# A hybrid transformer layer on eight cores: another order, layout and precision for the scores of the first attention

## The chip, the cores and the metric

The kernel runs on all 8 cores of one Trainium2 chip, one sequence of 256 tokens per core; the cores exchange nothing. The metric is the device time in microseconds of the slowest core. Instructions run on five engines: TensorE (PE, with PEld for its weight loads), VectorE (DVE), ScalarE (ACT), GpSimd (POOL) and SyncE (SP, here only DMA issues).

## The reference

Per sequence (x is 256 x 128, fp32) four blocks follow each other, each with a layer norm and a residual: attention A, a mixture of experts, attention B (one causal head), and the experts again. Only attention A is touched:

```
kv = x @ Wkv ; k, v = kv[:, :64], kv[:, 64:]           # one key/value head for all 16 query heads
q  = layer_norm(x) * gamma @ Wq                        # 16 heads of 64
k, v = [2 null keys ; k], [2 null values ; v]          # 258 keys
q = l2norm(q) * q_scale ; k = l2norm(k) * k_scale
sim = 8 * q @ k^T ; causal, the first 64 tokens see each other
out = softmax(sim) @ v ; x += out @ Wout
```

## The kernel before, in words

The 258 keys are cut in three blocks: block 0 holds the 2 null keys and tokens 0 to 125, block 1 the next 128, block 2 the last 2. The 16 heads are worked as 4 quads (g = 0 to 3) of 2 pairs (c = 0 to 7). For each quad:

- `project_queries(g)` (L884): two fp32 products of 256 columns into a PSUM bank. ScalarE squares them (`query_square`, L759; for quad 1 with eight accumulating instructions), VectorE sums (`query_sums`, L482) and floors (`query_squares`, L487), GpSimd raises to the power -1/2 (`query_norms`, L314), VectorE scales (`queries_scaled`, L495), TensorE turns (`transpose_queries`, L907).
- The turned queries are split in a rounded part by ScalarE (`query_rounded`, L770) and a rest by VectorE (`query_rests`, L501), stacked on 128 rows in fp32r. The keys get the same treatment (L777, L509). Keys leave PSUM by copies (`keys`, L452).
- `sims(j)` (L923): scores, keys on the partitions, by two fp32r products of about 508 columns (rounded keys, rest keys). The 13 score jobs stand in `JOBS` (L65): for each quad two "wide" ones (block 0, one per pair) and one "late" (block 1), then "ends" for the last tokens and block 2. `JOB_BANKS` spreads them over five PSUM banks.
- ScalarE takes the exponential of each job (`exps`, L782), GpSimd then zeroes what the mask forbids (`mask`, L319): two `affine_select` for a wide job, one for a late one.
- `weigh(g)` (L959): 24 fp32 products of 65 columns, two at a time on column halves of the array (48 records); VectorE divides (`heads_normed`, L515), TensorE turns (`transpose_heads`, L985), VectorE copies (`heads_take`, L524), and `project_out` (L1013) applies Wout.

All order is written out by hand. Each engine runs its own list strictly in order and waits on semaphores: VectorE's at L549 to L586, ScalarE's at L796 to L810, GpSimd's at L339 to L350, TensorE's at L1028 to L1093. TensorE also runs `spin`, products on zeros, where it would otherwise stand idle. SyncE loads x, three quarters of Wq, then, once those are there, `late` (weights for the later blocks), `wout` and `sdn`; GpSimd issues the load of `half` (832 KB) at L340; SyncE cuts `wdn_wide` from it afterwards. `gate_sums` (L1058), a product on `late`, stands in TensorE's list ahead of the first turned queries. What follows attention A (from L1095) is the same in both kernels but for names of banks.

Of the kernel before, what the change touches and what calls it, by code (L numbers as in the profile page):

```python
# [6 lines left out]
P = 128  # L7
# [17 lines left out]
EXP_ROOM = 80.0  # L25
KEYS0 = P - NULLS
# [40 lines left out]
JOB_BANKS = [1, 0, 4, 1, 0, 2, 3, 1, 0, 2, 3, 1, 0]  # L67
RING = 4
SUMMED_BY_ACT = 1
# [5 lines left out]
SPINS_STATS, SPINS_CENTRE, SPINS_TURNED, SPINS_APART = 2, 3, 6, (4, 8, 5)  # L75
SPINS_SIMS, SPINS_LATE = 4, 14
# [12 lines left out]
def hybrid_layer(nc, x_in, head_in, kvw_in, wq_in, wout_in, late_in, half_in, sdn_in, out):  # L89
    ctx = ExitStack()  # L90
    with ctx:
# [6 lines left out]
        def sem(name):  # L98
# [11 lines left out]
        s_act_sums, s_floor, s_var_psum, s_key_var, s_key_floor, s_key_rstd, s_values = [  # L110
            sem(n) for n in ("act_sums", "floor", "var_psum", "key_var", "key_floor", "key_rstd", "values")]
        s_xaT_psum, s_xaT, s_xgT = sem("xaT_psum"), sem("xaT"), sem("xgT")
        s_qk_scale, s_shift_chain, s_shift = sem("qk_scale"), sem("shift_chain"), sem("shift")
        s_kv_psum, s_kv, s_ksq, s_kss_raw, s_kss, s_krn, s_kn = [
            sem(n) for n in ("kv_psum", "kv", "ksq", "kss_raw", "kss", "krn", "kn")]
        s_kT_psum, s_k_hi, s_k_lo = sem("kT_psum"), sem("k_hi"), sem("k_lo")
        s_q_psum, s_qsq, s_ss_raw, s_ss, s_rn, s_qn, s_qT_psum, s_q_hi, s_q_lo = [
            sem(n) for n in ("q_psum", "qsq", "ss_raw", "ss", "rn", "qn", "qT_psum", "q_hi", "q_lo")]
# [75 lines left out]
        kv = sb("kv", [P, BLOCKS, 2 * DH])  # L194
# [5 lines left out]
        k_hi = sb("k_hi", [P, BLOCKS, P], F32R)  # L200
        k_lo = sb("k_lo", [P, BLOCKS, P], F32R)
# [5 lines left out]
        q2 = sb("q2", [P, PAIRS, 2, SEQ], F32R)  # L207
# [41 lines left out]
        ring = [bank(f"ring{i}") for i in range(RING)]  # L249
# [3 lines left out]
        ends_out = yb[0:HEADS * ENDS, 0:VW]  # L253
# [3 lines left out]
        job_banks = ring + [tr]  # L257
        y_banks = [(ring[2][:, 0:P], ring[3][:, 0:P])] + [(tr[:, 0:P], yb[:, 0:P])] * 3
        unit_banks = [two[:, 0], two[:, 1], ring[3][:], ring[2][:], ring[1][:], ring[0][:]]
        shared_banks = [ring[1][:, 0:SEQ], ring[0][:, 0:SEQ]]  # L260
        q_banks = [two[:, 0], two[:, 1], ring[2][:], ring[3][:]]
# [27 lines left out]
        def _(pool):  # L289
# [8 lines left out]
            nc.gpsimd.memset(biased[:, :, EXPERTS:], LARGEST).then_inc(s_consts, 1)  # L298

# [14 lines left out]
            def query_norms(g):  # L314
                pool.wait_ge(s_ss, g + 1)
# [3 lines left out]
            def mask(j):  # L319
                job = JOBS[j]  # L320
                pool.wait_ge(s_exp, j + 1)
# [67 lines left out]
        def _(dve):  # L389
# [38 lines left out]
            ts(floor[:], mv[:, :, 1], L2_FLOOR2 * (1 + LN_EPS), L2_FLOOR2 * LN_EPS ** 2, ALU.mult, ALU.add).then_inc(s_floor, 1)  # L428
            dve.wait_ge(s_ld_head, 16)
# [3 lines left out]
            dve.wait_ge(s_xaT_psum, 2)  # L433
            dve.wait_ge(s_consts, 2)
            nc.vector.tensor_copy(xaT[:, NULLS:NULLS + SEQ], ring[3][:, 0:SEQ]).then_inc(s_xaT, 1)

# [5 lines left out]
            ts(shift[:], bound_max[:, 1:2], 0.0, None, ALU.min).then_inc(s_shift, 1)  # L442

            def key_vars():

                dve.wait_ge(s_var_psum, 1)
                dve.wait_ge(s_ld_kvw, 16)
                tt(key_var[:], yb[:, 0:BLOCKS], field(kvw, KVW_AT, "key_eps"), ALU.add).then_inc(s_key_var, 1)
                dve.wait_ge(s_key_var, 1)
                ts(key_floor[:], key_var[:], L2_FLOOR2, None, ALU.mult).then_inc(s_key_floor, 1)  # L450

            def keys():  # L452
                dve.wait_ge(s_kv_psum, 1)
                got = ring[1][:, 0:3 * P].rearrange("p (b d) -> p b d", b=BLOCKS)
                nc.vector.tensor_copy(kv[:, 1:], got[:, 1:]).then_inc(s_kv, 1)
                tt(kv[:, 0], got[:, 0], field(kvw, KVW_AT, "nullpad"), ALU.add).then_inc(s_kv, 1)
                dve.wait_ge(s_kv, 2)
                k = kv[:, :, 0:DH]
                tt(ksq[:], k, k, ALU.mult).then_inc(s_ksq, 1)
                dve.wait_ge(s_ksq, 1)  # L460
                nc.vector.tensor_reduce(kss[:, 0], ksq[:], AX.X, ALU.add).then_inc(s_kss_raw, 1)
                key_vars()
                dve.wait_ge(s_kss_raw, 1)
                dve.wait_ge(s_key_floor, 1)
                tt(kss[:, 1], kss[:, 0], key_floor[:], ALU.max).then_inc(s_kss, 1)

            def values():
                dve.wait_ge(s_key_rstd, 1)
                dve.wait_ge(s_consts, 3)
                tt(vals[:, :, 0:DH], kv[:, :, DH:], key_rstd[:].unsqueeze(2).to_broadcast([P, BLOCKS, DH]),  # L470
                   ALU.mult).then_inc(s_values, 1)

            def keys_scaled():
                dve.wait_ge(s_krn, 1)
                k = kv[:, :, 0:DH].unsqueeze(2).to_broadcast([P, BLOCKS, 2, DH])
                r = krn[:].unsqueeze(2).unsqueeze(3).to_broadcast([P, BLOCKS, 2, DH])
                tt(kn[:], k, r, ALU.mult).then_inc(s_kn, 1)

            def quads_summed(g):
                return g + 1 if g < SUMMED_BY_ACT else g  # L480

            def query_sums(g):  # L482
                dve.wait_ge(s_qsq, quads_summed(g))
# [3 lines left out]
            def query_squares(g):  # L487
                if g == SUMMED_BY_ACT:
                    dve.wait_ge(s_act_sums, 1)
                else:  # L490
                    dve.wait_ge(s_ss_raw, quads_summed(g))
# [3 lines left out]
            def queries_scaled(g):  # L495
                dve.wait_ge(s_rn, g + 1)
# [3 lines left out]

            def query_rests(g):  # L501
                src = (tr, yb)[g % 2][:].rearrange("p (j q) -> p j q", j=2)
                for s in range(2):
                    dve.wait_ge(s_q_hi, 2 * g + s + 1)
                    own, other = slice(s * DH, s * DH + DH), slice(DH - s * DH, 2 * DH - s * DH)
                    last = tt(q2[other, 2 * g:2 * g + 2, s, :], src[own], q2[own, 2 * g:2 * g + 2, s, :].bitcast(F32), ALU.subtract)  # L506
                last.then_inc(s_q_lo, 1)

            def key_rests():  # L509
                dve.wait_ge(s_k_hi, 1)  # L510
                dve.wait_ge(s_qk_scale, 1)
                nc.vector.scalar_tensor_tensor(k_lo[:], ring[0][:, 0:3 * P].rearrange("p (b k) -> p b k", b=BLOCKS), qk_scale[:],  # L512
                                               k_hi[:].bitcast(F32), op0=ALU.mult, op1=ALU.subtract).then_inc(s_k_lo, 1)
# [10 lines left out]
            def heads_take(g):  # L524
                dve.wait_ge(s_oT_psum, g + 1)
                nc.vector.tensor_copy(oT[:, 2 * g:2 * g + 2, 0:MAIN],  # L526
                                      tr[:, 0:2 * MAIN].rearrange("p (j q) -> p j q", j=2)).then_inc(s_oT, 1)

            def last_heads_take():
                for t, at, n in ((0, 0, KEYS0), (1, KEYS0, P)):  # L530
                    dve.wait_ge(s_oT_psum, QUADS + t)
                    nc.vector.tensor_copy(oT[:, 2 * QUADS - 2:, at:at + n],
                                          (tr, yb)[t][:, 0:2 * P].rearrange("p (j q) -> p j q", j=2)[:, :, 0:n]).then_inc(s_oT, 1)
# [8 lines left out]
            def ends_take():  # L542
                dve.wait_ge(s_oT_ends_psum, 1)
                n = PAIRS * ENDS
                for h in range(2):
                    nc.vector.tensor_copy(oT[h * DH:h * DH + DH, :, MAIN:],
                                          ring[0][0:DH, h * n:h * n + n].rearrange("p (c q) -> p c q", q=ENDS)).then_inc(s_oT_ends, 1)

            query_sums(0)  # L549
            query_squares(0)  # L550
            keys()
            queries_scaled(0)
            query_squares(1)
            query_sums(2)
            keys_scaled()
            query_squares(2)
            query_rests(0)
            key_rests()
            queries_scaled(1)
            values()  # L560
            dve.wait_ge(s_gate_sums_psum, 1)
            ts(gate_sums[:], yb[:, 0:EXPERTS], 0.5, None, ALU.mult).then_inc(s_gate_sums, 1)
            query_sums(3)
            query_squares(3)
            query_rests(1)
            queries_scaled(2)
            queries_scaled(3)
            heads_normed(0)
            query_rests(2)
            query_rests(3)  # L570
# [3 lines left out]
            heads_normed(1)  # L574
            heads_take(0)
            heads_take(1)
            dve.wait_ge(s_ld_half, 16)
# [3 lines left out]
            heads_normed(2)  # L581
            ends_normed()
            heads_take(2)
            ends_take()
# [10 lines left out]
            def experts(n, order=range(TILES)):  # L595
# [37 lines left out]
                for k in range(RING):  # L633
                    g = ring[k][:].rearrange("p (e q) -> p e q", e=2)
# [111 lines left out]
        def _(act):  # L746
# [11 lines left out]

            def query_square(g):  # L759
                act.wait_ge(s_q_psum, g + 1)  # L760
                if g == SUMMED_BY_ACT:
                    for t in range(TILES):
                        for h in range(4):
                            at = slice(t * QCOLS + h * DH, t * QCOLS + h * DH + DH)
                            last = activate(qsq[:, g, at], q_banks[g][:, at], ACT.Square, accum_out=ss[:, g, 0, t, h:h + 1])
                    last.then_inc(s_act_sums, 1)
# [599 lines left out]
```

## Time and profile before

| | us |
|---|---|
| median of 3 runs (71.11 to 73.59) | 71.26 |
| the profiled execution | 71.64 |
| its span on the slowest core (core 2) | 69.6 |
| spans of the 8 cores | 68.3 to 69.6 |
| PE / PEld busy | 60.3 / 47.6 |
| DVE / ACT / POOL busy | 45.0 / 32.2 / 25.3 |

The profiled execution's own time is 2.0 us above its longest span; that part lies around the instructions. Busy times are of core 2 over the whole span, and spinning counts as busy for TensorE. Times in rows are from the start of the core's span.

### The profile page before, as it was taken

How to read it: one execution, taken by the hardware profiler on the slowest of the kernel's cores; microseconds unless marked ns; L12 is line 12 of the kernel's file. 1: busy time of each engine (PE TensorE's matmuls, PEld its weight loads, DVE VectorE, ACT ScalarE, POOL GpSimd, SP SyncE). 2: the span in 40 equal slices, each digit the busy share in tenths (PEclk: the TensorE clock that was granted, in tenths of full speed). 3: DMA queues.
4: the chain of work that ended last, by engine and by line, in shares of the span. 5: the costliest groups of instructions: out<-in, count | busy, mean ns of one | idle time of the engine just before them, and what ended most of it. 6: DMA issues, size and time to landing. Idle time of an engine off the chain costs nothing.

```text
span 69.6 us, 1582 instructions; the slowest of 8 cores (68.3 to 69.6 us)
## 1 busy us (share of the span) xinstructions
PE 60.3 (87%) x580; PEld 47.6 (68%) x580; DVE 45.0 (65%) x151; ACT 32.2 (46%) x79; POOL 25.3 (36%) x55
## 2 busy tenths in 40 slices
PE   3999999396896979999999989999959999999720
PEld 2567988282685867898899856877937865777410
DVE  0256395739749589748754676999563448879930
ACT  0442319175882997977000035297202462457800
POOL 5300486993495721992000066400040000629200
PEclk9999999999999999999999999999999999999999
DMA  0866288999701444300000000000000000000002
GB/s 0 141 129 223 13 210 176 229 158 161 146 21 49 98 86 99 92 1 0 0 9 0 0 0 9 0 0 0 9 0 0 0 0 0 0 0 0 0 0 75
DMA packets 3671, 3.71 MB, mean 53 GB/s; under 512 B 464, under 2 KB 3280, under 8 KB 3664
## 3 DMA queue, kind: packets, MB, share of 16 engines
q1 hardware_dynamic: 2944, 2.37, 14.4%
q0 software_dynamic: 144, 0.85, 7.6%
q10 hardware_dynamic: 576, 0.40, 3.3%
q8 instruction: 4, 0.07, 0.4%
q14 instruction: 3, 0.02, 0.1%
HBM read 4.34 MB, written 0.13 MB: 64 GB/s over the span
## 4 chain that ended last, share of the span: by engine, by line
PE 56%; DMA 16%; DVE 8%; ACT 7%; issue 4%; POOL 2%; SPq 2%; DVEq 0%; ACTq 0%
PE ring L876 24%; PE two L876 14%; DMA late<-in_late 9%; DMA wq<-in_wq 7%; PE yb L876 4%; ACT hq L868 3%; PE ring L1131 3%; PE tr L876 3%; PE tr L994 2%; DVE q L506 2%; PE tr L918 1%; SPq L270 1%; POOL rstd L302 1%; DVE hv L721 1%; ACT p L786 1%
## 5 line engine op out<-in xcount | busy, mean ns | idle before, releaser
L302 POOL TENSOR_TENSOR rstd<-ve,neghalf 128x2 f32<-128x2 f32 x3 | 2.1, 705 | 22.9 <-DVE ve L406 22.9
L876 PE MATMUL ring<-idle 128*128 128x256 bf16 x56 | 9.4, 311 | 1.1 <-DVE idle L421 1.1
L876 PEld LDWEIGHTS ring<-idle 128*128 128x128 bf16 x56 | 5.9, 110 | 3.0 <-DVE idle L421 1.1
L316 POOL TENSOR_TENSOR rn<-ss,neghalf 128x8 f32<-128x8 f32 x4 | 6.6, 1647 | 1.0 <-DVE ss L493 1.0
L876 PE MATMUL two<-vals,p 128*64 128x65 f32 x192 | 6.7, 224 | 0.2 <-POOL p L327 0.2
L327 POOL TENSOR_SCALAR_AFFINE_SELECT p<-p 128x128 f32<-128x128 f32 (+1 forms) x16 | 4.3, 295 | 6.3 <-ACT p L786 6.1
L876 PEld LDWEIGHTS two<-vals,p 128*64 128x64 f32 x192 | 6.0, 138 | 0.9 <-issue 0.7
L876 PE MATMUL ring<-q,k_hi 128*128 128x508 f32 (+3 forms) x14 | 5.3, 382 | 1.5 <-issue 1.0
L786 ACT ACTIVATE p<-ring,shift 128x508 f32<-128x508 f32 x8 | 5.1, 684 | 3.1 <-PE ring L876 3.1
L876 PE MATMUL ring<-q,k_lo 128*128 128x508 f32 (+3 forms) x14 | 4.9, 371 | 0.1
L876 PE MATMUL ring<-wout,oT 128*128 128x128 f32 x32 | 4.3, 281 | 0.0
L506 DVE TENSOR_TENSOR q<-tr,q 64x512 fp32r<-64x512 f32 x4 | 2.8, 689 | 2.2 <-ACT q L775 2.2
L876 PEld LDWEIGHTS ring<-q,k_hi 128*128 128x128 f32 (+1 forms) x14 | 2.5, 180 | 2.3 <-issue 1.2
L876 PEld LDWEIGHTS ring<-wout,oT 128*128 128x128 f32 x32 | 3.8, 191 | 0.2
L876 PE MATMUL tr<-idle 128*128 128x256 bf16 x26 | 3.8, 272 | 0.0
L817 ACT ACTIVATE xT<-ring 128x256 f32<-128x256 f32 x1 | 0.4, 384 | 7.3 <-PE ring L1100 7.3
L506 DVE TENSOR_TENSOR q<-yb,q 64x512 fp32r<-64x512 f32 x4 | 2.8, 689 | 1.3 <-ACT q L775 1.2
L775 ACT CAST q<-tr 64x512 fp32r<-64x512 f32 x4 | 2.3, 580 | 1.9 <-PE tr L918 1.9
L526 DVE COPY oT<-tr 128x508 f32<-128x508 f32 x3 | 2.1, 685 | 1.7 <-PE tr L994 1.7
L520 DVE TENSOR_TENSOR on<-two,rd 128x256 f32<-128x256 f32 x8 | 3.0, 420 | 0.1
L484 DVE TENSOR_REDUCE ss<-qsq 128x8 f32<-128x512 f32 x3 | 2.0, 682 | 1.6 <-ACT qsq L768 1.6
L876 PEld LDWEIGHTS ring<-q,k_lo 128*128 128x128 f32 (+1 forms) x14 | 2.5, 181 | 0.8 <-DVE k_lo L512 0.5
(236 smaller groups left out, 150.9 us busy)
## 6 DMA issues: line engine op xcount, KB each, us to landing
half<-in_half POOLq DMA_DIRECT2D x1, 832.0 KB, 12.6
wout<-in_wout SPq DMA_DIRECT2D x1, 512.0 KB, 7.2
wdn_wide<-in_half SPq DMA_DIRECT2D x8, 64.0 KB, 2.3
late<-in_late SPq DMA_DIRECT2D x1, 396.0 KB, 6.3
wq<-in_wq SPq DMA_DIRECT2D x3, 128.0 KB, 4.7
wdn_wide<-in_half SPq DMA_DIRECT2D x8, 24.0 KB, 2.4
kvw<-in_kvw ACTq DMA_DIRECT2D x1, 129.5 KB, 4.9
wq<-in_wq ACTq DMA_DIRECT2D x1, 128.0 KB, 5.1
```

The source lines that it names most:

```text
L302: nc.gpsimd.tensor_tensor(rstd[:], ve[:], neghalf[:, 0:TILES], ALU.pow).then_inc(s_rstd, 1)
L316: nc.gpsimd.tensor_tensor(rn[:, g].rearrange("p t h -> p (t h)"), ss[:, g, 1].rearrange("p t h -> p (t h)"), neghalf[:], ALU.pow).then_inc ...
L327: last = nc.gpsimd.affine_select(out=part, in_=part, compare_op=ALU.is_ge, fill=0.0, base=base, pattern=[[0, 2], [step, n]], channel_multi ...
L484: nc.vector.tensor_reduce(ss[:, g, 0].rearrange("p t h -> p (t h)"), qsq[:, g].rearrange("p (h d) -> p h d", d=DH), AX.X, ALU.add).then_in ...
L506: last = tt(q2[other, 2 * g:2 * g + 2, s, :], src[own], q2[own, 2 * g:2 * g + 2, s, :].bitcast(F32), ALU.subtract)
L520: last = tt(on[:, g, t], heads_out[:, t, :, 0:DH], rd[:, g, t].unsqueeze(2).to_broadcast([P, 4, DH]), ALU.mult)
L526: nc.vector.tensor_copy(oT[:, 2 * g:2 * g + 2, 0:MAIN], tr[:, 0:2 * MAIN].rearrange("p (j q) -> p j q", j=2)).then_inc(s_oT, 1)
L775: nc.scalar.copy(q2[own, 2 * g:2 * g + 2, s, :], src[own]).then_inc(s_q_hi, 1)
L786: activate(p0[:, job[1]], src[:, 0:2 * MAIN].rearrange("p (s q) -> p s q", s=2), ACT.Exp, bias=shift[:]).then_inc(s_exp, 1)
L868: activate(hq[:, BLOCK_UNITS[u][0]:BLOCK_UNITS[u][-1] + 1, :], hv[:, BLOCK_UNITS[u][0]:BLOCK_UNITS[u][-1] + 1, :], ACT.Square).then_inc(s_ ...
L876: return nc.tensor.matmul(out_, lhsT, rhs, start=start, stop=stop, skip_group_check=True)
L1131: last = nc.tensor.transpose((ring[k] if e != 1 else ring[3])[:, at:at + P], gate_w[:, t, e:e + 1].to_broadcast([P, P]), ident)
```

## The change

- Quad 0 is worked as two pairs, each with its own projection (128 columns per product), norm, scaling and transposition; the key norms stand between them.
- Keys and values are used from PSUM; the null keys are added there by one more fp32 product (`ident` x `nullpad`). The key rows' variances come from two products, not four.
- No rounded parts and rests: queries and keys are copied once after turning (`qT`, `kT`), and scores are plain fp32 products of 254 or 256 columns, one per head of the pair, on row halves 0 to 63 and 64 to 127 of the array, into two neighbouring banks. ScalarE's exponential reads both.
- Scores have two double banks, used in turn (`score_banks[j % 2]`), not five single ones.
- For quad 0 TensorE adds -1e30 by bf16 products on masks that GpSimd makes at the start; GpSimd masks the other quads as before, but after `query_norms(3)`.
- Squares of quad 1 are two ordinary instructions. `q_ends`, a zero-padded copy of the last queries, is new on ScalarE.
- The orders of all engines change; `half` is issued later on GpSimd, `gate_sums` stands later on TensorE, the copy to `wup_mixed` later on VectorE, and most spins at the start are gone.

The core of the diff (banks and semaphores left out):

```diff
 (GpSimd)
+            for tile in (identb, wide_mask, late_mask):
+                nc.gpsimd.memset(tile[:], 0.0).then_inc(s_mask_made, 1)
...
+            for part, base, step, n in ((wide_mask[:, 0:PREFIX], PREFIX + NULLS - 1, 0, PREFIX),
+                                        (wide_mask[:, PREFIX:], PREFIX + NULLS, 1, KEYS0 - PREFIX), (late_mask[:], 0, 1, P)):
+                nc.gpsimd.affine_select(out=part, in_=part, compare_op=ALU.is_ge, fill=MASKED, base=base, ...
...
-            pool.wait_ge(s_ld_wq[QUADS - 1], 16)
+            key_rstds()
+            pair_norms(0)
+            key_norms()
+            pair_norms(1)
+            query_norms(1)
             pool.dma_start(half[:], half_in).then_inc(s_ld_half, 16)
-            query_norms(0)
-            key_norms()
-            query_norms(1)
-            key_rstds()
             query_norms(2)
-            for j in range(3):
-                mask(j)
             query_norms(3)
-            for j in range(3, len(JOBS)):
-                mask(j)
+            for job in POOL_MASKS:
+                mask(job)
 (VectorE)
+            pair_sums(0)
+            key_sums()
+            pair_sums(1)
+            pair_scaled(0)
+            half_sums(0)
+            keys_scaled(0, 1)
+            keys_scaled(1, BLOCKS)
+            half_sums(1)
             query_squares(1)
+            pair_scaled(1)
+            values()
+            dve.wait_ge(s_pair_turned[1], 1)
+            nc.vector.tensor_copy(qT[:, 1, :], pair_turned_banks[1]).then_inc(s_pair_qT[1], 1)
...
+            queries_scaled(1)
             query_sums(2)
             query_squares(2)
+            heads_normed(0)
+            queries_scaled(2)
             query_sums(3)
             query_squares(3)
+            heads_normed(1)
             queries_scaled(3)
 (ScalarE)
+            pair_square(0)
+            key_square()
+            pair_square(1)
+            half_squares()
+            act.wait_ge(s_pair_turned[0], 1)
+            nc.scalar.copy(qT[:, 0, :], pair_turned_banks[0]).then_inc(s_pair_qT[0], 1)
+            keys_turned(0, 1, kT_first)
+            keys_turned(1, BLOCKS, kT_rest)
             act.wait_ge(s_shift, 1)
+            exps(0)
+            query_square(2)
+            exps(1)
+            exps(2)
+            queries_turned(1)
+            query_square(3)
+            exps(3)
+            exps(4)
+            exps(5)
+            queries_turned(2)
...
 (TensorE)
+                mm(kv_bank[:, 0:P], ident, field(kvw, KVW_AT, "nullpad"), True, False)
...
+                if j >= 2:
+                    pe.wait_ge(s_exp, j - 1)
...
+                    for s in range(2):
+                        rows = slice(s * DH, s * DH + DH)
+                        if job[0] == "wide":
+                            last = mm(dst[:, s, 0:MAIN], kT[rows, 0, :], qT[rows, job[1], 0:MAIN], masked, True)
+                        else:
+                            last = mm(dst[:, s, 0:2 * P], kT[rows, 1, :], qT[rows, 2 * job[1]:2 * job[1] + 2, KEYS0:MAIN], masked, True)
...
+            project_pair(0)
             project_keys()
+            project_pair(1)
             project_queries(1)
+            spin(SPINS_APART, ring[2])
+            transpose_pair(0)
+            transpose_keys(0, 1, kT_first)
+            transpose_keys(1, BLOCKS, kT_rest)
+            masks(0)
...
+            sims(0)
             project_queries(2)
+            transpose_pair(1)
             pe.wait_ge(s_ld_late, 16)
...
+            mm(two[:, 1, 0:EXPERTS], ones[:], lt("gate")).then_inc(s_gate_sums_psum, 1)
+            masks(1)
+            sims(1)
+            masks(2)
+            sims(2)
...
+            weigh(0, between=turn_second)      # turn_second: transpose_queries(1), project_queries(3)
+            sims(3)
+            sims(4)
+            sims(5)
+            weigh(1, between=lambda: transpose_queries(2))
+            wides(2)
+            transpose_heads(0)
+            late_sims(2)
             transpose_queries(3)
+            transpose_heads(1)
+            wides(3)
+            late_sims(3)
             sims(JOBS.index(("ends",)))
             weigh(2)
```

## Rows read from the trace of the kernel before

**Rows 1.** Spans of two cores, from the view of all cores.

```profile
core 0: 69.1 us, clock 1.000
core 2: 69.6 us, clock 1.000
```

**Rows 2.** Chain that ended last, core 2, in time: start us, us, what.

```profile
7.11 6.29 DMA late<-in_late
13.44 0.39 PE yb L876 x2
...
15.67 0.55 DVE q L506
...
21.48 1.65 PE ring L876 x6
...
24.01 1.55 PE two L876 x48
```

**Rows 3.** Busy time by stretch: length, then engines, granted clock, DMA share, GB/s.

```profile
26.04:30.38 4.34, 4.34 (x27) 3.47 (x27) 3.04 (x7) 3.87 (x8) 2.66 (x9) 1.00 0.34 78
...
33.90:39.30 5.40, 5.40 (x84) 5.30 (x84) 3.01 (x10) 0.00 (x0) 0.00 (x0) 1.00 0.01 3
```

**Rows 4.** TensorE's waits from 5 to 40 us, core 2: total, times, longest.

```profile
PE yb L876 <- DMA late<-in_late: 1.1, 1, 1.1
PE ring L876 <- issue: 1.0, 2, 0.5
PE ring L876 <- DVE q L506: 0.5, 1, 0.5
```

**Rows 5.** Timeline of core 2: start, length, engine, line, operation, what, count.

```profile
6.19 1.13 PE L876 MATMUL two<-wq,xgT 128*128 128x256 f32 x4
...
18.42 1.10 POOL L327 TENSOR_SCALAR_AFFINE_SELECT p<-p 128x128 f32<-128x128 f32 x4 [2.19 <-ACT p L786]
...
19.12 1.82 PE L876 MATMUL two<-vals,p 128*64 128x65 f32 x48 [0.17 <-POOL p L327]
...
22.21 1.26 ACT L786 ACTIVATE p<-ring,shift 128x508 f32<-128x508 f32 x2 [1.66 <-PE ring L876]
...
23.94 1.62 PE L876 MATMUL two<-vals,p 128*64 128x65 f32 x48
...
33.83 1.62 PE L876 MATMUL two<-vals,p 128*64 128x65 f32 x48
```

**Rows 6.** Timeline of core 0: the first projection and the last weighing.

```profile
6.68 1.13 PE L876 MATMUL two<-wq,xgT 128*128 128x256 f32 x4 [0.73 <-ACT xgT L757]
...
33.12 1.62 PE L876 MATMUL two<-vals,p 128*64 128x65 f32 x48
```

**Rows 7.** Instruction groups, shapes apart, 5 to 40 us: busy, mean ns, idle before.

```profile
L316 POOL TENSOR_TENSOR rn<-ss,neghalf 128x8 f32<-128x8 f32 x4 | 6.6, 1647 | 1.0 <-DVE ss L493 1.0
...
L520 DVE TENSOR_TENSOR on<-two,rd 128x256 f32<-128x256 f32 x8 | 3.0, 420 | 0.1
...
L327 POOL TENSOR_SCALAR_AFFINE_SELECT p<-p 128x128 f32<-128x128 f32 x8 | 2.4, 299 | 6.3 <-ACT p L786 6.1
...
L775 ACT CAST q<-tr 64x512 fp32r<-64x512 f32 x4 | 2.3, 580 | 1.9 <-PE tr L918 1.9
...
L484 DVE TENSOR_REDUCE ss<-qsq 128x8 f32<-128x512 f32 x3 | 2.0, 682 | 1.6 <-ACT qsq L768 1.6
...
L499 DVE TENSOR_TENSOR qn<-two,rn 128x512 f32<-128x512 f32 x2 | 1.4, 686 | 0.0
...
L308 POOL TENSOR_TENSOR krn<-kss,neghalf 128x3 f32<-128x3 f32 x1 | 0.9, 855 | 0.2 <-DVE kss L465 0.2
...
L517 DVE RECIPROCAL rd<-two 128x8 f32<-128x8 f32 x4 | 0.8, 206 | 1.1 <-PE two L876 1.0
...
L493 DVE TENSOR_TENSOR ss<-ss,floor 128x8 f32<-128x8 f32 x4 | 0.7, 165 | 0.6 <-ACT qsq L765 0.6
```

More of the change, by code:

```diff
@@ L25 @@
 EXP_ROOM = 80.0
+MASKED = -1e30
 KEYS0 = P - NULLS
@@ L246, in hybrid_layer @@
         probT = sb("probT", [P, 3 * P])
-        ring = [bank(f"ring{i}") for i in range(RING)]
+        score_banks = [bank(f"scores{i}", (P, 2, 512)) for i in range(2)]
+        ring = [score_banks[i // 2][:, i % 2] for i in range(RING)]
         two = bank("two", (P, 2, 512))
@@ L757, in _ @@
             activate(xgT[:], ring[0][:, 0:SEQ], ACT.Copy, scale=hd("gamma")).then_inc(s_xgT, 1)
-            def query_square(g):
[L760 to L766, printed above, removed]
-                else:
-                    activate(qsq[:, g], q_banks[g], ACT.Square).then_inc(s_qsq, 1)
@@ L810, in _ @@
+            exps(8)
+            queries_turned(3)
+            act.wait_ge(s_pair_qT[1], 1)
+            act.wait_ge(s_qT, QUADS - 1)
+            act.wait_ge(s_consts, 6)
+            for s in range(2):
+                rows = slice(s * DH, s * DH + DH)
+                nc.scalar.copy(q_ends[rows, s], qT[rows, :, MAIN:]).then_inc(s_q_ends, 1)
+            for j in range(9, len(JOBS)):
                 exps(j)
@@ new lines, in masks @@
+            def masks(j):
+                job, dst = JOBS[j], score_banks[j % 2]
+                pe.wait_ge(s_mask_made, 7)
+                if j >= 2:
+                    pe.wait_ge(s_exp, j - 1)
+                if j == 0:
+                    pe.wait_ge(s_pair_qT[0], 1)
+                elif j == 1:
+                    pe.wait_ge(s_kT, 1)
+                    pe.wait_ge(s_values, 1)
+                elif j == 3:
+                    pe.wait_ge(s_qT, 1)
+                for s in range(2):
+                    if job[0] == "wide":
+                        mm(dst[:, s, 0:KEYS0], identb[:], wide_mask[:], True, False)
+                    else:
+                        mm(dst[:, s, 0:2 * P], identb[:], late_mask[:].unsqueeze(1).to_broadcast([P, 2, P]), True, False)
@@ L942, in sims @@
+            def sims(j):
+                job, dst = JOBS[j], score_banks[j % 2]
+                masked = job in POOL_MASKS
+                pe.wait_ge(s_kT, 1 if job[0] == "wide" else 2)
+                if j >= 2:
+                    pe.wait_ge(s_exp, j - 1)
+                if job[0] == "ends":
+                    pe.wait_ge(s_q_ends, 2)
                     n = HEADS * ENDS
                     for b in range(BLOCKS):
-                        rows = P if b < 2 else ENDS
-                        for keys, _ in both_parts:
-                            last = mm(dst[0:rows, b * n:(b + 1) * n], keys[:, b, 0:rows],
-                                      q2[:, :, :, MAIN:].rearrange("p c s q -> p s c q"), keys is k_hi, keys is k_lo)
+                        keys = P if b < 2 else ENDS
+                        last = mm(dst[0:keys, 0, b * n:(b + 1) * n], kT[:, b, 0:keys], q_ends[:].rearrange("p s c q -> p (s c q)"))
+                else:
+                    g = job[1] if job[0] == "late" else job[1] // 2
+                    if g == 0:
+                        for c in (0, 1) if job[0] == "late" else (job[1],):
+                            pe.wait_ge(s_pair_qT[c], 1)
+                    else:
+                        pe.wait_ge(s_qT, g)
+                    for s in range(2):
+                        rows = slice(s * DH, s * DH + DH)
+                        if job[0] == "wide":
+                            last = mm(dst[:, s, 0:MAIN], kT[rows, 0, :], qT[rows, job[1], 0:MAIN], masked, True)
+                        else:
+                            last = mm(dst[:, s, 0:2 * P], kT[rows, 1, :], qT[rows, 2 * job[1]:2 * job[1] + 2, KEYS0:MAIN], masked, True)
@@ L1058, in _ @@
-            mm(yb[:, 0:EXPERTS], ones[:], lt("gate")).then_inc(s_gate_sums_psum, 1)
-            transpose_queries(0)
-            transpose_keys()
-            project_queries(3)
-            spin(SPINS_SIMS, ring[1])
-            def sims_of(g):
-                for j, job in enumerate(JOBS):
-                    if job in (("wide", 2 * g), ("wide", 2 * g + 1), ("late", g)):
-                        sims(j)
-            sims_of(0)
-            transpose_queries(1)
-            weigh(0)
-            sims_of(1)
```

352 lines of the change are left out of this document (169 added, 183 removed).

## The prediction

> **What bounds the kernel now.** I read the view of all cores first: in the profiled execution core 2 took 69.6 us and core 0 69.1 [rows 1]. That execution took 71.64 us, so 2.04 lie around the span; it stands 0.4 above the median of 71.26. Then the chain of waits [rows 2]. Up to 17 us it runs through loads and short hops between engines. On core 2 it hangs on the load of `late`, landed at 13.40, for which TensorE stood 1.1 us [rows 4] ahead of the first turned queries. From about 21.5 us it is TensorE nearly alone, with two pauses of half a microsecond at the starts of score groups, whose queries came late from the rests [rows 2, 4]. The stretches agree: TensorE is busy for 4.34 of 4.34 us and 5.40 of 5.40, at full clock [rows 3]. So early on latency counts, then TensorE's own work. The change touches attention A alone, so I ask when the last weighing starts; behind it all is as before. Core 0, where `late` was in time, takes 33.12 - 6.68 = 26.44 us from its first projection to it; core 2 takes 33.83 - 6.19 = 27.64 [rows 5, 6].
>
> **Part 1: the start, to the end of the first weighing.** I count from the first projection at 6.19 us. The small pow on GpSimd costs 0.855 us for 3 columns and 1.647 for 8 [rows 7], so some 0.16 a column and 1.01 for the 4 columns of a pair. GpSimd: key_rstds 7.0 to 7.9, pair 0 to 9.0, keys to 9.8, pair 1 to 10.8. VectorE's pieces of 256 columns cost 0.42 each [rows 7]; it scales pair 0 at 9.3 to 9.7, and the keys by 10.8. Turning and copying give the first score job at 11.1 and its exponential at 12.0 (before: 17.7). Two key variance products, the halved squares and the extra null product (two more records of 0.11) lie beside this chain. The masks are made on GpSimd before 5 us, under the loads; without that cover they would cost about six selects of 0.3 [rows 7], 1.8 us. Pair 1 is turned behind project_queries(2) (four records at 0.22, 0.9 us), at 12.7; the second job follows at 13.6, the third at 14.4. `late` is wanted only at 12.9. `half` now waits behind five pows and no longer shares the DMA engines with it, so I price that load at nothing; uncovered it would cost up to the 1.1 us of now. The first weighing starts at 15.1 with a third of its 1.55 us [rows 2]; then come transpose_queries(1) (0.45) and project_queries(3) (0.87), both moved into it, then the other two thirds: it ends at 18.1, with about 1.0 of the weighing, against 20.9 on core 2 and 19.7 on a core that didn't stall. The mask products are 0.3 us of TensorE in all, and save GpSimd's 0.7 us between the exponential and the weighing [rows 5].
>
> **Part 2: the wait that the change puts in.** GpSimd now runs query_norms(3) ahead of its first mask. That norm needs VectorE's sums of quad 3, which stand behind heads_normed(0), which waits for the end of the first weighing. The second weighing needs that first mask. So from 18.1: heads_normed(0) 1.0 (reciprocal 0.206, two products of 0.42 overlapping a little), queries_scaled(2) 0.62, sums 0.62, floor 0.24, the pow 1.65, two selects and their hops 0.7, all from [rows 7]: 4.85 us. The second weighing starts at 22.9. Meanwhile TensorE has only score jobs 3 to 5, about 1.9 us, and then both score banks are full: it stands some 3 us. Before, weigh(1) stood at 23.94 on core 2 [rows 5], so 22.8 without the stall: the lead of 1.6 us is gone, and less work is done, since query turns of quads 2 and 3 (0.9 us) are still to come.
>
> **Part 3: from there to the last weighing.** Before, a group of three score jobs took TensorE 1.65 us [rows 2]. Plain fp32 takes two records of 254 columns per head, each 0.21 us. No row shows row halves. The nearest is the weighing on column halves: 24 products of 65 columns in 1.55 us [rows 2], 0.065 each, where 65 columns at the pace of the other fp32 products (256 columns in 0.44) would take 0.11. So halves do run side by side, though with two records each in order, a job alone lasts about 0.63 and one behind another 0.43. Bounds for 12 jobs: nothing gained or lost against 0.55, and 0.85 each (no overlap). I take overlap. But two double banks bind each job to the exponential two before it. One of those takes 0.6 to 0.68 [rows 5], and queries_turned(3) (0.58 [rows 7]) and two small copies stand in ScalarE's list between them. Following both lists from the second weighing's end at 25.1: jobs 6 to 8 with transpose_heads(0) to 27.5, two transposes to 28.4, job 9 at 28.9 behind the turned queries, 11 at 30.4 behind exponential 9, the ends at 31.1. The third weighing starts at 31.4; the masks of the ends, at 33.1, hold its little successor; the last starts at 34.75. `wup_mixed` on VectorE fits in front of heads_normed(3), half landing long before; `wdn_wide` (issued after half) still ends before the layer norm needs ScalarE.
>
> **The sum.** 34.75 - 6.19 = 28.56 us, against 26.44 on an unstalled core: 2.1 slower. On core 0 that gives a span of 71.2 and 73.2 us. Jobs back to back that I set as alone return up to 0.4, and the median of the runs lies 0.4 below the profiled one: 72.8 us, 2% above 71.26. Unknowns: the overlap above, and what a change of the array's shape costs. The weighings, which change to column halves, show at most 0.17 us idle ahead of them [rows 5]. The change makes some 14 more such changes: 0 to 2.4 us, taken at nothing beyond the pauses in which most of them fall, and both ends kept.
>
> The Trainium skill (TensorEngine Tiling, Key Properties) says that changing the tiling mode drains TensorE. By it the 14 changes would each cost something; the trace's small pauses agree in kind. With 0.17 each outside waits (about half), the sum would be 1.2 us more.
>
> **The rivals.**
> (a) The mask chain as above: 72.8 us, own range 71.6 to 74.0. For it speak the written orders and the rows; chance 0.46.
> (b) Not slower. The stall for `late` decides which core is slowest now, and no core has it after; if the first weighing ends by 17.2 instead of 18.1 (0.9 less of hops, which I added up one by one), all follows earlier: 72.8 - 0.9 - 0.3 for jobs that then run ahead of the exponentials = 71.6 us, no change. It decides if the end of the first weighing lies at or under 17.2 on core 2's clock. Chance 0.27.
> (c) Faster: the sums of quad 3 and ScalarE don't hold TensorE, so the 2.8 us by which core 2's first weighing ended earlier mostly survive, less 0.9 of moved turns: 71.26 - 1.9 = 69.4. Against it: the order of GpSimd's list. Chance 0.09.
> (d) Row halves don't run side by side: 12 jobs at 0.85 instead of 0.43 to 0.55, 3.6 to 5 us, of which 1.2 fall in the pause: about 76 us. Against it the column halves. Chance 0.06.
> (e) TensorE's clock. The rows show 1.00 throughout, that is 2.4 GHz, with no pause over 1.1 us [rows 3, 4]; a pause of 3 us is new. If the chip grants 1.2 GHz behind it, the second weighing with its turn (1.55 + 0.45) takes twice as long: 72.8 + 2.0 = 74.8. Chance 0.12. The Trainium skill (TensorE: Matmul & The Clock Gate, The HAM clock gate) says that idleness takes the clock back to the lower level; no row here shows such a pause.
>
> **How the numbers follow.** This kernel's measurement tells about 2% from no change, 69.8 to 72.7 us. Slower: rather more than half of (a), 0.27, with (d), (e) and a bit of (b): 0.47. Same: most of (b) and the rest of (a) with a bit of (c): 0.46. Faster: 0.07 of (c). The range 70.6 to 74.8 leaves out nearly all of (c), (d) and half of (e), under 0.2. Both signs of a small difference being likely, (a)'s own range stands above.
>
> **What would show it.** Right: first exponential near 12 us; weigh(0) over at 17 to 18.5; TensorE idle 2 to 3.5 us ahead of weigh(1), its releaser GpSimd's mask, and query_norms(3) just before that; a second loss where score jobs wait for exponentials. Wrong: weigh(1) starting under 21.5, score jobs of 0.85 us, a granted clock under 1, or a first exponential after 14.

## The result, and the profile after

The changed kernel takes 77.64 us (median of 4 runs, 77.36 to 78.22), the kernel before beside it 71.59: a ratio of 1.084 (95% interval 1.068 to 1.100). It is slower by 8%, where I had forecast 2% (72.8 us, 70.6 to 74.8). The profiled execution took 77.52 us, its slowest core 75.8. Medians here and below are over all runs of a version, while a ratio compares only its fast runs with those of the kernel before run beside them, leaving out runs over 1.5% above the fastest of their kernel and runs in which one die is over 1% longer at a lower clock.

The view of all cores says first what kind of loss it is. Before, the cores lay within 1.3 us of each other, at clocks of 0.99 to 1.00. Now they spread over 3.9 us:

```profile
core 0: 71.9 us, clock 0.987
core 5: 75.8 us, clock 0.951
```

Core 0 lost 2.8 us to its own time before [rows 1]. Core 5 went from 68.7 to 75.8 us, which is more than twice that loss. The page of core 5, in 40 slices of its span (granted clock and TensorE in tenths), shows where its clock went:

```profile
PE   4999998989970699987999999999995899999830
...
PEclk9999999999998555899999999999999999999998
```

The 13th slice (22.7 to 24.6 us) holds almost no work of TensorE, and the clock falls in it, to 0.5 for the next three slices. A granted clock of 1.00 is 2.4 GHz, one of 0.50 is 1.2 GHz, and what lies between is a stretch with some of both. The timeline of core 5 (start, length, engine, line, operation; in brackets the idle time before it and its releaser) names the cause of the empty slice:

```profile
20.61 0.21 DVE L532 RECIPROCAL rd<-two 128x8 f32<-128x8 f32 x1 [3.54 <-PE two L911]
20.85 0.76 DVE L535 TENSOR_TENSOR on<-two,rd 128x256 f32<-128x256 f32 x2
21.52 0.68 DVE L528 TENSOR_TENSOR qn<-yb,rn 128x512 f32<-128x512 f32 x1
22.12 0.68 DVE L516 TENSOR_REDUCE ss<-qsq 128x8 f32<-128x512 f32 x1
22.83 0.17 DVE L522 TENSOR_TENSOR ss<-ss,floor 128x8 f32<-128x8 f32 x1
23.07 1.64 POOL L340 TENSOR_TENSOR rn<-ss,neghalf 128x8 f32<-128x8 f32 x1 [4.25 <-DVE ss L522]
24.67 1.03 POOL L355 TENSOR_SCALAR_AFFINE_SELECT p<-p 128x128 f32<-128x128 f32 x4
```

That is the chain of Part 2 of the prediction, link by link: the first weighing ends, VectorE divides, scales and sums, GpSimd computes query_norms(3), and only then masks. TensorE's rows of core 0 carry the main numbers:

```profile
6.78 0.71 PE L911 MATMUL two<-wq,xgT 128*128 128x128 f32 x4 [0.76 <-ACT xgT L772]
...
17.90 1.15 PE L911 MATMUL two<-vals,p 128*64 128x65 f32 x32
...
23.86 0.69 PE L911 MATMUL two<-vals,p 128*64 128x65 f32 x16 [2.64 <-POOL p L355]
...
36.18 1.62 PE L911 MATMUL two<-vals,p 128*64 128x65 f32 x48
```

The first weighing ends at 19.0, the second begins 4.9 us later, behind 2.64 us of idleness. From the first projection to the last weighing core 0 takes 29.40 us; it took 26.44 before [rows 6]. On core 5 the second weighing and all that follows it run at half the clock for a while (length of the stretch, engines' busy time, granted clock, DMA share, GB/s):

```profile
24.00:26.00 2.00, 0.64 (x12) 0.67 (x14) 0.00 (x0) 0.00 (x0) 2.00 (x6) 0.50 0.28 67
26.00:28.00 2.00, 2.00 (x24) 1.55 (x22) 0.00 (x0) 0.42 (x1) 0.29 (x1) 0.50 0.46 100
28.00:30.00 2.00, 2.00 (x31) 1.80 (x29) 0.44 (x2) 0.17 (x1) 0.00 (x0) 0.50 0.41 94
30.00:32.00 2.00, 2.00 (x14) 1.39 (x12) 1.39 (x5) 1.26 (x2) 0.54 (x2) 0.81 0.43 97
```

From the second weighing's start to the last one's, core 5 takes 40.08 - 25.36 = 14.7 us, core 0 12.3, core 1 15.1. Six of the eight cores fell so in this execution, and the stretch took them 1.4 to 2.8 us longer than core 0; cores 0 and 3 had the same pause and did not fall. In each of the other three executions one core alone kept a mean clock of 0.98 or more (0.986 or 0.987), and seven lay at 0.928 to 0.973.

Core 5 has a second loss, at the start:

```profile
5.42 0.63 PE L911 MATMUL scores<-idle 128*128 128x256 bf16 x2
...
6.56 1.20 PE L911 MATMUL two<-wq,xgT 128*128 128x128 f32 x4
...
7.98 1.49 PE L911 MATMUL scores<-kvw,xaT 128*128 128x128 f32 x6
```

On core 0 the same groups take 0.38, 0.71 and 0.83 us. Core 3 is like core 5. So the half pace is no fall at the projection: the two spins ahead of it already run at that pace on core 5. The granted clock of that stretch is given as 1.00 on both, so the half pace is read from the lengths alone. It costs 1.7 us up to the first weighing (17.34 - 6.56 against 15.83 - 6.78). The two losses, 1.7 and 2.4 us, less 0.2 for an earlier projection, are the 3.9 us between cores 0 and 5.

### The profile page after: what moved, and what is told of

It reads as the page before. It is cut to its first block, busy times and chain, and to the rows that moved or that the text cites. A ratio compares the mean times of both kernels' runs of the same rounds, so it can differ in the third digit from the quotient of the medians.

```text
span 75.8 us, 1602 instructions; the slowest of 8 cores (71.9 to 75.8 us)
## 1 busy us (share of the span) xinstructions
PE 65.1 (86%) x591; PEld 50.0 (66%) x591; DVE 39.7 (52%) x146; ACT 30.5 (40%) x66; POOL 25.0 (33%) x59
## 4 chain that ended last, share of the span: by engine, by line
PE 39%; ACT 5%; DVE 5%; issue 2%; POOL 1%; DVEq 0%
PE scores L911 18%; PE two L911 8%; ACT hq L903 3%; PE tr L911 3%; PE scores L1210 3%; PE yb L911 2%; POOL rstd L326 1%; DVE hv L736 1%; PE scores L1308 1%; PE yb L1064 1%; PE scores L1319 1%; PE scores L1179 1%; DVE gates L730 1%; ACT xT L889 1%; ACT xT L852 1%
## 5 line engine op out<-in xcount | busy, mean ns | idle before, releaser
L911 PE MATMUL scores<-idle 128*128 128x256 bf16 x52 | 9.2, 318 | 1.2 <-DVE idle L447 1.1
L911 PE MATMUL scores<-qT,kT 64*128 64x254 f32 (+1 forms) x48 | 8.2, 441 | 1.5 <-issue 0.8
L911 PEld LDWEIGHTS scores<-idle 128*128 128x128 bf16 x52 | 5.5, 112 | 3.1 <-DVE idle L447 1.1
L805 ACT ACTIVATE p<-scores,shift 128x508 f32<-128x508 f32 x8 | 5.1, 682 | 5.3 <-PE scores L911 5.3
L911 PEld LDWEIGHTS scores<-qT,kT 64*128 64x128 f32 x48 | 4.5, 208 | 3.4 <-issue 2.9
L911 PE MATMUL scores<-wout,oT 128*128 128x128 f32 x32 | 4.3, 281 | 0.0
L911 PEld LDWEIGHTS scores<-wout,oT 128*128 128x128 f32 x32 | 3.8, 191 | 0.2
L807 ACT ACTIVATE p<-scores,shift 128x512 f32<-128x512 f32 x4 | 2.8, 688 | 1.3 <-PE scores L911 1.3
L863 ACT ACTIVATE hr<-two 128x512 bf16<-128x512 f32 x4 | 2.3, 596 | 1.5 <-PE two L911 1.4
L903 ACT ACTIVATE hq<-hv 128x512 bf16<-128x512 bf16 x4 | 2.4, 631 | 0.4 <-DVE hv L736 0.4
```

What stands on the lines that cost most here:

```text
L805: activate(p0[:, job[1]], src[:, :, 0:MAIN], ACT.Exp, bias=shift[:]).then_inc(s_exp, 1)
L807: activate(p1[:, 2 * job[1]:2 * job[1] + 2].rearrange("p c s q -> p s c q"), src[:, :, 0:2 * P].rearrange("p s (c q) -> p s c q", c=2), AC ...
L863: activate(hr[:, 2 * u - 2:2 * u, :], UP_BANKS[i].rearrange("p (a b) -> p a b", a=2), ACT.Relu).then_inc(s_relu, 1)
L903: activate(hq[:, BLOCK_UNITS[u][0]:BLOCK_UNITS[u][-1] + 1, :], hv[:, BLOCK_UNITS[u][0]:BLOCK_UNITS[u][-1] + 1, :], ACT.Square).then_inc(s_ ...
L911: return nc.tensor.matmul(out_, lhsT, rhs, start=start, stop=stop, skip_group_check=True)
```

## The experiments

In the experiments, "both repairs" means two edits of the changed kernel together: GpSimd masks quad 1 before query_norms(3), and TensorE runs six spins at the start. My theory after the result: three costs that add. (A) the order of GpSimd's list makes a pause of 2.6 us; (B) behind such a pause the clock is at its lower level on most cores; (C) with most spins gone, and small products in their place, some cores do their first projections at half pace. The main rival: the new scores (plain fp32, two double banks, no overlap of row halves) cost the time.

**The masks first.** GpSimd masks quad 1 before query_norms(3).

```diff
+            for job in POOL_MASKS[:3]:
+                mask(job)
             query_norms(3)
-            for job in POOL_MASKS:
+            for job in POOL_MASKS[3:]:
                 mask(job)
```

> The changed kernel with one edit: GpSimd masks quad 1 (three jobs) before query_norms(3), not after. Theory (the written order opens a pause of TensorE ahead of the second weighing, and where the pause falls on a core, the clock goes to 1.2 GHz behind it): the second weighing starts about 2.5 us earlier, its wait is under 0.7 us, no core shows a clock of 0.5 behind it, and the kernel takes 72 to 73.5 us, of the changed kernel's 77.6. Rival (the new score products and the two double banks cost the time; the pause only takes up slack): under 1.5 us are gained, 76 us or more.

Measured: 73.46 us, ratio to the kernel before 1.022 (1.014 to 1.029): 4.2 us of 6 are back. On its core 0 the second weighing starts 3.3 us behind the start of the first one's second part, not 6.0, and waits for nothing:

```profile
17.38 1.15 PE L913 MATMUL two<-vals,p 128*64 128x65 f32 x32
...
20.66 0.69 PE L913 MATMUL two<-vals,p 128*64 128x65 f32 x16
```

No core's clock falls behind it; cores 1 and 5 again run at half pace at the start, and are longer than the rest (71.9 and 70.8 against 68.4 to 69.3). The theory holds in time and in the second weighing's wait, and the rival is out. The clock is not wholly safe without the long pause: in two of the other three executions one core shows a mean clock of 0.963 or 0.976 and takes 71.6 or 71.1 us. They left no trace, so the place of that fall is unknown.

**Spins in the pause.** The order stays, TensorE spins.

```diff
             sims(5)
+            pe.wait_ge(s_on, 1)
+            for _ in range(20):
+                mm(two[:, 0, 4 * VW:], idle[:, 0:P], idle[:, 0:512 - 4 * VW])
             weigh(1, between=lambda: transpose_queries(2))
```

> The changed kernel with 20 products on zeros (252 columns, some 2.1 us) in TensorE's pause ahead of the second weighing, nothing else. Theory (pause and clock are two costs): the second weighing starts where it did, within 0.2 us, the clock stays at 1.00 behind it, and the slowest core gains 2 to 3 us: 74.5 to 75.5 us. Rival (the low clock is a limit of power or of the die, not an answer to idleness): the clock still falls and the time stays at 77 to 78 us, or more.

Measured: 75.91 us, ratio 1.055 (1.048 to 1.063), 1.7 us less than the changed kernel. That is 0.4 us outside what I wrote. The slow start is still there: it makes core 4 of the profiled execution 73.5 us long against 71.5 to 72.1 on the others, and in the three other executions three to five cores stand at 73.4 to 74.3 with mean clocks of 0.987 or more. Timeline of its core 0:

```profile
17.36 1.15 PE L911 MATMUL two<-vals,p 128*64 128x65 f32 x32
...
23.32 0.69 PE L911 MATMUL two<-vals,p 128*64 128x65 f32 x16 [0.39 <-POOL p L355]
```

The second weighing starts as late as before (5.96 us behind the row above, as in the changed kernel), but no core's clock falls behind it, though TensorE does more work. The spins alone took away the low clock behind this pause, so it follows the idleness and is no limit of load.

**Six spins at the start.**

```diff
-SPINS_STATS, SPINS_CENTRE, SPINS_TURNED, SPINS_APART = 2, 3, 2, 4
+SPINS_STATS, SPINS_CENTRE, SPINS_TURNED, SPINS_APART = 2, 3, 6, 4
```

> The changed kernel with 6 spins again behind the first transpositions, as before, not 2. Theory (two of eight cores ran their first projections at half pace since too little work stood ahead of them): all cores take about 0.7 us for the first pair's projection and not 1.2, the slowest gains 1.3 us: 76 to 76.8 us. Rival (that pace is chance at the start of a run and spins don't matter): 77.3 to 78 us, with some cores at 1.2 us again.

Measured: 76.94 us, ratio 1.072 (1.063 to 1.082). Seven cores take 0.69 to 0.71 us for the first pair's projection; core 1, whose projection comes latest (8.23 us), takes 1.20. So six spins don't secure the start. Whether they help can't be told from this time, as its interval overlaps that of the changed kernel (1.068 to 1.100); the next experiment tells. Seven of eight cores fell behind the pause.

**Both repairs.** Masks first and six spins.

> The changed kernel with both: masks of quad 1 before query_norms(3) and 6 spins at the start. Theory: 71.3 to 72.5 us, about the kernel before (71.3 to 71.6), since the pause, the clock behind it and the slow start are the whole difference. Rival (the new scores and the two double banks cost a microsecond or more beside them): 73 us or more.

Measured: 71.99 us, ratio 0.999 (0.994 to 1.003). With the order of masks and the spins mended, the kernel equals the one before within half a per cent, so these two edits take back the whole loss. What the rest of the change costs and gives back cancels; its parts were not measured one by one. Against masks first with two spins (1.014 to 1.029) the intervals lie apart, so the spins are worth about 2%. They still don't secure the start: three of the ten executions took 72.87 to 73.32 us, each with one core 0.9 to 1.7 us longer than the next. They left no trace.

**The kernel before with two spins.** Is (C) a matter of spins alone?

```diff
-SPINS_STATS, SPINS_CENTRE, SPINS_TURNED, SPINS_APART = 2, 3, 6, (4, 8, 5)
+SPINS_STATS, SPINS_CENTRE, SPINS_TURNED, SPINS_APART = 2, 3, 2, (4, 8, 5)
```

> The kernel before with 2 spins behind the first transpositions, not 6, nothing else. Theory (spins at that place decide whether the clock is at its upper level when the projections begin): one to three of eight cores take 1.2 us or more for longer over the first projection and the keys, the slowest core loses 0.5 to 1.3 us, 72.3 to 73 us. Rival (the slow start comes from the changed kernel's own small products there): no core is slow, 71.3 to 72 us.

Measured: 71.31 us, ratio 0.996 (0.992 to 1.001). My expectation of the time fell. Cores 4 and 6 take 1.47 and 1.51 us over the first projection, not 1.13, as the theory had it, but are near their pace again at the keys (0.94 and 0.83 us), and nothing is lost in this execution. Three of the ten executions took 72.55, 72.98 and 76.21 us; in the last one core took 74.1 us and the others 68.0 to 68.6, all at clocks of 0.99 to 1.00. They left no trace, so it stays open whether fewer spins now and then cost a core much. In the other seven they cost nothing.

**The variances later.** Masks first, two spins, and the two products of 2 columns behind the key projection, where the old kernel had its four.

```diff
             spin(SPINS_TURNED, ring[2])
+            project_pair(0)
+            project_keys()
             moved = shift_ident
             mm(yb[:, 0:2], moved[:, 0:P], mv[:, :, 1], True, False)
             mm(yb[:, 1:3], moved[:, P:], mv[:, :, 1], False, True).then_inc(s_var_psum, 1)
-            project_pair(0)
-            project_keys()
```

> The changed kernel with masks of quad 1 before query_norms(3) and 2 spins at the start, and the two small products for the key variances (2 columns each) behind the key projection, where they stood before, not ahead of the first projection. Theory (the small products in place of spins keep the clock low at the start on some cores): no core takes 1.2 us over the first pair and 1.4 over the keys at once; GpSimd's chain starts 0.8 us later, so 72.3 to 73.2 us. Rival (the half pace is drawn by spins alone or by chance): one or two cores at half pace again, and 73.5 us or more.

Measured: 73.17 us, ratio 1.024 (1.016 to 1.031). The keys take 0.83 us on all eight cores, though the first projection is slow on some (up to 1.22), so the long half pace did not come in this execution; in exchange GpSimd's first pow starts at 8.26 to 8.82 (7.42 on core 0 of the changed kernel) and the first weighing comes later on all (16.4 to 16.9 on seven of them). On core 3 the clock fell to 0.50 from 13 to 16 us, and the same projection that takes 1.13 us elsewhere took 1.81:

```profile
10.62 0.45 PE L957 MATMUL scores<-shift_ident,qn 128*128 128x128 f32 x2 [0.86 <-DVE qn L509]
...
12.74 1.81 PE L913 MATMUL yb<-wq,xgT 128*128 128x256 f32 x4
```

All eight cores had that wait of 0.86 us and a second of 0.25, and one of them fell. The time is that of masks first with two spins, so nothing is gained. It fits the theory that the small products ahead of the projection prolong the half pace; with so few cores concerned I don't call it shown, all the more since two of the other executions have one or two cores of 71.7 and 72.0 us at mean clocks of 0.995 to 0.998.

**The kernel before with the norm in front.** Does one list's order do the same harm there?

```diff
-            for j in range(3):
-                mask(j)
             query_norms(3)
-            for j in range(3, len(JOBS)):
+            for j in range(len(JOBS)):
                 mask(j)
```

> The kernel before with GpSimd's query_norms(3) ahead of its first mask, not behind the third, nothing else. Theory (one norm in front of a mask is a pause for TensorE): the first weighing starts 1.5 to 2.2 us later, later score work fills part of it, and the time is 72.5 to 74 us; a pause of about 2 us, shorter than the changed kernel's, leaves the clock at 1.00 on most cores. Rival (the lists are elastic, other work fills it): under 0.5 us, 71.4 to 72.3 us.

Measured: 74.01 us, ratio 1.038 (1.028 to 1.048). One row of core 7 shows wait and clock at once, a weighing of 2.87 us:

```profile
20.29 2.87 PE L874 MATMUL two<-vals,p 128*64 128x65 f32 x48 [2.16 <-POOL p L327]
```

On the cores that did not fall the same weighing takes 1.67 us. All cores paused 2.2 us, and three of them (4, 5, 7) had a low clock behind it. Over the six executions two to five of the eight cores show mean clocks of 0.976 or less, on either die. The rival is out: the lists are not elastic.

**All masks on TensorE.** Six spins and `MASKED_BY_PE = 4`: only the masks of the ends are left on GpSimd, so none that the second weighing needs stands behind query_norms(3).

```diff
+                if j >= 3 and not masked:
+                    masks(j)
```

> The version with both repairs (6 spins at the start; no mask behind query_norms(3)), but here because TensorE adds the masks of all quads and GpSimd masks only the ends. Theory (with the pause gone TensorE bounds this stretch, so more products cost their own time): nine mask groups of 0.1 to 0.25 us, 1.0 to 2.0 us slower than with both repairs, 73 to 74 us. Rival (GpSimd's selects still hold the weighings, so their removal pays for the products): 71.5 to 72.2 us.

Measured: 73.67 us, ratio 1.032 (1.025 to 1.039), 1.7 us over both repairs. As the theory said: TensorE bounds this stretch, and nine mask groups cost about 0.2 us each.

**Do row halves run side by side?** Both heads' products on rows 0 to 63, so that the second head's scores are wrong.

```diff
-                        rows = slice(s * DH, s * DH + DH)
+                        rows = slice(0, DH)
```

> The version with both repairs, where both heads' score products stand on rows 0 to 63 of the array (so the second head's scores are those of the first: that part of the result is left out). Theory (row halves run side by side, shortening a job from 0.85 to 0.63 us alone and from 0.85 to about 0.5 behind another): 12 jobs cost 0.2 to 0.35 us more each, 2 to 3.5 us in all, 74 to 75.5 us. Rival (the halves overlap little, or waits for exponentials hide the products): under 0.7 us.

Measured: 76.15 us, ratio 1.062 (1.054 to 1.071), 4.2 us over both repairs. On core 3 the way from the first projection to the last weighing takes 30.8 us, against 26.7 with both repairs. Four groups of records, the first two from both repairs (core 3: two wide jobs, one late), then the same from this kernel (core 3: two wide jobs, one late):

```profile
23.32 1.13 PE L913 MATMUL scores<-qT,kT 64*128 64x254 f32 x8
...
24.97 0.70 PE L913 MATMUL scores<-qT,kT 64*128 64x256 f32 x4
```

```profile
25.89 1.98 PE L913 MATMUL scores<-qT,kT 64*128 64x254 f32 x8
...
28.39 1.13 PE L913 MATMUL scores<-qT,kT 64*128 64x256 f32 x4
```

On two row halves a pair of jobs occupies 1.06 us (to the next group's start), on one 1.91. So the products of the two heads do run side by side on row halves. I had written 74 to 75.5 us; the time is 0.65 above that.

**Score jobs between the parts of a weighing.** Both repairs, jobs 5 and 11 moved.

```diff
-            sims(5)
...
+            def late_second():
+                sims(5)
+                transpose_queries(2)
...
-            weigh(1, between=lambda: transpose_queries(2))
+            weigh(1, between=late_second)
...
+            def late_last():
+                late_sims(3)
+                sims(JOBS.index(("ends",)))
+            weigh(2, between=late_last)
```

> The version with both repairs, and the score jobs that wait 0.4 us each for an exponential in the double banks (jobs 5 and 11, with the ends) moved between the two parts of the second and third weighing. Theory (two double banks cost the waits that the trace shows, and weighing fills them): 0.4 to 0.8 us less than with both repairs, 71.2 to 71.6 us, about equal to or 1% under the kernel before. Rival (the late job then arrives too late, and the weighing waits for its exponential and mask instead): no gain or a loss, 72 to 72.6 us.

Measured: 72.31 us, ratio 1.013 (1.007 to 1.019): a miss. Waits of core 1 (total, times, longest):

```profile
PE two L913 <- POOL p L355: 1.1, 1, 1.1
...
PE two L913 <- POOL p L359: 0.3, 1, 0.3
```

Job 5 had filled the time in which GpSimd masks job 3; moved, it left TensorE waiting 1.07 us. That pause left the clock at 1.00 on all cores.

**Job 11 alone.** As the last, but only `weigh(2, between=late_last)`.

> The version with both repairs, and only job 11 and the ends moved between the two parts of the third weighing; the second stays. Theory (moving job 5 cost 1.1 us of waiting for GpSimd's select, moving job 11 gained 0.3 us, by the traces of the last four runs): 0.2 to 0.4 us under the version with both repairs, ratio to the kernel before 0.990 to 0.998. Rival (the ends' exponential and select, now later, hold the products behind the weighing): a ratio of 1.000 or more.

Measured: 71.13 us against 71.59, ratio 0.994 (0.991 to 0.998). It is the one version here whose whole interval lies below the kernel before, by half a per cent.

**The pause alone.** The changed kernel, 6 spins at the start and 20 in the pause.

> The changed kernel with its order of masks, 6 spins at the start and 20 products on zeros in the pause: the clock held at both places, only the pause itself left. Theory (three costs that add): the pause alone is worth the 2.6 us that the second weighing starts later than with the order repaired, so 72.0 + 2.6 = 74.6, 74.2 to 75.0 us. Rival (part of the pause is given back later by waits for exponentials that then vanish): 73.2 to 73.9 us.

Measured: 74.43 us, ratio 1.043 (1.033 to 1.053). The theory holds. In its trace the second weighing starts 5.96 us behind the start of the first one's second part, with both repairs 3.28: the pause costs 2.7 us, and from there to the last weighing both take the same 12.3 us, so nothing of it is given back. By the medians of the runs that stand in the ratios (77.44, 74.43, 71.80 us), 2.6 of the 5.6 us between the changed kernel and both repairs are the pause and 3.0 are TensorE at half pace, behind the pause and at the start. The three were not all measured on one chip; by their ratios (1.084, 1.043, 0.999) it is 3.2 and 2.9.

## Why the prediction was wrong

- **Part 1, the start.** First weighing over at 18.1, counted from a projection at 6.19: 11.9 us. Core 0 took 12.2 (19.0 - 6.78). Held within 0.3 us. The first exponential came 5.7 us after the projection (12.46 - 6.78), forecast 5.8. The load of `late` no longer held TensorE. What failed in this part: the spins that go were never priced, and the variance products were set as costless beside the chain. On two of eight cores the half pace there cost 1.7 us, and the slowest core is what counts.
- **Part 2, the wait put in.** Predicted 4.85 us from the first weighing's end to the second's start, and some 3 us of idleness: measured 4.9 and 2.64 on core 0, released by GpSimd's mask, with query_norms(3) right ahead of it. Right in kind and size. The terms as listed add up to 4.83, not 4.85, and three of them (0.62, 0.62, 0.24) are not the durations of [rows 7] (0.69, 0.68, 0.17) but steps with overlap and hops; from start to start they came out at 0.60, 0.71 and 0.24.
- **Part 3, to the last weighing.** Jobs of 0.63 us alone and 0.43 to 0.55 in a row, with overlap: 0.63 and 0.53 measured, so 0.43 was too little for a job in a row. From the second weighing to the last I had 34.75 - 22.9 = 11.85; core 0 took 12.32. Up to job 11 core 0 follows the forecast within 0.1 us; then the ends' products took 0.71 us (32.01 to 32.72) for 0.3, and the last weighing started 3.46 us behind the third for 3.35. The sum, 28.56 us, came out at 29.40. On a core whose clock held, the forecast was 0.8 us short. The step from 73.2 to 72.8 takes off only one of the two amounts of 0.4 us that the sum names; with both it would be 72.4.
- **The step that failed** is rival (e), TensorE's clock. I gave it 0.12, as something beside the forecast, because no row had shown a fall, while I forecast the very pause that none of those rows contained. A granted clock under 1 was one of my own signs of being wrong. In the changed kernel it happened on six cores of eight. Its size, 2.0 us, was near (1.4 to 2.8 us in the profiled run). The Trainium skill (TensorE: Matmul & The Clock Gate, The HAM clock gate) said that the clock returns to its lower level after idleness; the trace agrees on six cores, with 0.50 behind 2.64 us, and on two the clock stayed at 1.00. The term should have been in the sum; with the slow start of Part 1 it makes up the 3.9 us between cores 0 and 5.
- **Rivals.** (b), no change, needed the first weighing over by 17.2; it was later on every core in the time since its projection. (c) fell with the wait. (d), no overlap, is refuted by the same-rows run. The cost of changing the array's shape, kept as 0 to 2.4 us, is at most a part of the 0.8 us by which core 0 exceeded the sum; no run separates it. The 0.17 us that I took as its price and as a sign of the drain has GpSimd's mask as its releaser in [rows 5], so it shows neither.

In sum, the wait was right and its consequence for the clock was left out of the sum, together with the half pace at the start. The range was built on cores whose clock holds. For those it would have held, but the middle would still have been low: with the clock held at both places the kernel took 74.43 us, ratio 1.043, where I had 72.8 and 2%. Of that, 0.8 us are the terms above; the other 0.8 is that the slowest core of that run, core 1, began its first projection at 7.45 us, where my span of 71.2 us took the 6.68 of core 0.

## What to carry to other kernels

When a change puts a wait of microseconds in front of TensorE, price the work behind it at the lower clock too, on the slowest core, not on the typical one; and look in the old trace for a pause as long before calling the clock safe. Where engines run fixed lists, follow the list of the engine that releases the next stage: one norm placed ahead of a mask, which saves nothing, cost 2.7 us here, and on most cores 1.4 to 2.8 us more through the clock. A gap that TensorE can't avoid is better filled with products on zeros; one that a reordering removes is better removed.

## What the runs showed of the hardware

- Waits of TensorE from 10 us on and the clock behind them, in the traces: 0.39 us and 1.07 us, none of 8 cores low; 0.86 us with 0.25 behind it, 1 of 8; 2.16 us, 3 of 8; 2.64 us, 6 of 8 and in another run 7 of 8. The same wait leaves one core alone and halves the pace of the next, so the slowest of eight is hit far more surely than any one core. The length alone doesn't decide it.
- At the start a core can run products at half pace (1.20 us for 0.71, 1.49 for 0.83 in the changed kernel) while its granted clock is given as 1.00. Lengths of equal groups, core against core, show it; the clock's row doesn't.
- Plain fp32 on row halves of the array (64 rows, 254 columns, two records per head) takes 0.53 us a job in a row and 0.63 alone, and 0.96 and 1.06 with both heads on the same rows.
